# Feed forward and mixing as one program per engine, with half of each norm's sum added by GpSimd

### What is the reference?

```python
# end of stage three: y is the residual, F = 1024
y2 = rmsnorm(y, ff_norm_w)
y = y + jax.nn.silu(y2 @ ff_w1) * (y2 @ ff_w3) @ ff_w2
x = _layernorm(x + y)

# stage four, C = 256
x_prev = jnp.concatenate([jnp.zeros((B, 1, C), x.dtype), x[:, :-1, :]], axis=1)
xr = mu_r * x + (1.0 - mu_r) * x_prev
xk = mu_k * x + (1.0 - mu_k) * x_prev
r = jax.nn.sigmoid(jnp.einsum('btc,dc->btd', xr, W_r))
k = jnp.einsum('btc,dc->btd', xk, W_k)
k_act = jnp.square(jax.nn.relu(k))
out = r * jnp.einsum('btc,dc->btd', k_act, W_v)
x = _layernorm(x + out)
```

### What was edited?

The two functions become one, with one set of semaphores and no barrier between them. VectorE computes the mixed inputs of mixing's first block ahead of the last block's residual sum; TensorE goes from the last down products to mixing's products, and the last layer norm of the feed forward is laid among the products of mixing's first block. The mixed inputs take the buffers of `mid` and `x_old`, and the mixing's products take the feed forward's PSUM banks. In all three norms GpSimd first adds the two channel halves (128x512 each) in SBUF, and TensorE multiplies the sum once instead of each half. The mean of the block before moves on TensorE from behind the Wr products to ahead of them. The bodies of the mixing's functions on VectorE are otherwise as before. The diff, without the old function's body:

```diff
         with x_in_sbuf("x_last") as x, ExitStack() as last:
             weights = [last.enter_context(nc.sbuf_tensor("mix_" + w, [P, KD, D], F32)) for w in ("wr", "wk", "wv")]
             mu = last.enter_context(nc.sbuf_tensor("mu", [P, 2 * KD], F32))
-            delta_feed_forward(nc, io, x, list(zip(weights + [mu], ("mix_wr", "mix_wk", "mix_wv", "mu"))), ones)
-            nc.all_engine_barrier()
-            channel_mix(nc, io, x, weights, mu, ones)
+            feed_forward_and_mix(nc, io, x, weights, mu, ones)
...
@@ -92,7 +90,7 @@
 
 
 
-    def __init__(self, nc, ctx, name, ones, centred=True):
+    def __init__(self, nc, ctx, name, ones, centred=True, folded=False):
         self.nc, self.name, self.ones, self.centred = nc, name, ones, centred
         sem = lambda s: ctx.semaphore(f"{name}_{s}")
         self.mean_ready, self.centre_ready = sem("mean_ready"), sem("centre_ready")
@@ -103,7 +101,14 @@
             return ctx.enter_context(nc.sbuf_tensor(f"{name}_{part}", shape, F32))
 
         self.square, self.centre = sb("square", [P, KD, BLK]), sb("centre", [P, KD, BLK])
+        if folded:
+            self.z_sum_ready, self.square_sum_ready = sem("z_sum_ready"), sem("square_sum_ready")
+        if folded is True:
+            self.sums_in(ctx)
         self.std, self.rstd, self.eps = sb("std", [P, BLK]), sb("rstd", [P, BLK]), sb("eps", [P, 1])
+
+    def sums_in(self, scope):
+        self.z_sum, self.square_sum = (scope.enter_context(self.nc.sbuf_tensor(f"{self.name}_{part}", [P, BLK], F32)) for part in ("z_sum", "square_sum"))
 
     def tensor_mean(self, pe, z, z_ready, z_value, mean_psum):
         pe.wait_ge(z_ready, z_value + START)
@@ -116,6 +121,24 @@
         for k in range(KD):
             mm = self.nc.tensor.matmul(var_psum, self.ones[:], self.square[:, k], start=(k == 0), stop=(k == KD - 1))
         mm.then_inc(self.var_ready, 1)
+
+    def pool_sum(self, pool, n, z, z_ready):
+        pool.wait_ge(z_ready, n + 1 + START)
+        pool.wait_ge(self.mean_ready, n + START)
+        self.nc.gpsimd.tensor_tensor(self.z_sum[:], z[:, 0], z[:, 1], ALU.add).then_inc(self.z_sum_ready, 1)
+
+    def pool_square(self, pool, n):
+        pool.wait_ge(self.square_ready, n + 1 + START)
+        pool.wait_ge(self.var_ready, n + START)
+        self.nc.gpsimd.tensor_tensor(self.square_sum[:], self.square[:, 0], self.square[:, 1], ALU.add).then_inc(self.square_sum_ready, 1)
+
+    def tensor_mean_of_sum(self, pe, n, mean_psum):
+        pe.wait_ge(self.z_sum_ready, n + 1 + START)
+        self.nc.tensor.matmul(mean_psum, self.ones[:], self.z_sum[:], start=True, stop=True).then_inc(self.mean_ready, 1)
+
+    def tensor_var_of_sum(self, pe, n, var_psum):
+        pe.wait_ge(self.square_sum_ready, n + 1 + START)
+        self.nc.tensor.matmul(var_psum, self.ones[:], self.square_sum[:], start=True, stop=True).then_inc(self.var_ready, 1)
 
...
-def delta_feed_forward(nc, io, x, mix_weights, ones):
+def feed_forward_and_mix(nc, io, x, weights, mu, ones):
...
-        rms = Norm(nc, ctx, "f_rms", ones, centred=False)
-        norm = Norm(nc, ctx, "f_norm", ones)
+        rms = Norm(nc, ctx, "f_rms", ones, centred=False, folded=True)
+        norm = Norm(nc, ctx, "f_norm", ones, folded=True)
...
+        wr, wk, wv = weights
+        step = sb("mix_step", [P, KD, BLK])
+        xr2, xk2 = ([t[:, j] for j in range(2)] for t in (mid, x_old))
+        r, k_relu, k_act = sb("mix_r", [P, KD, BLK]), sb("k_relu", [P, KD, BLK]), sb("k_act", [P, KD, BLK])
+        mz, y = sb("mix_z", [P, KD, BLK]), sb("mix_y", [P, 2, KD, BLK])
+        mnorm = Norm(nc, ctx, "mix_norm", ones, folded=True)
+        r_ps, k_ps, v_ps = gate_ps, up_ps, acc
+        step_ready, xk_ready, xr_ready = sem("mix_step_ready"), sem("xk_ready"), sem("xr_ready")
+        k_done, r_done, v_done = sem("mix_k_done"), sem("mix_r_done"), sem("mix_v_done")
+        relu_ready, r_ready, k_act_ready, gated, mz_ready = sem("relu_ready"), sem("mix_r_ready"), sem("k_act_ready"), sem("gated"), sem("mix_z_ready")
+        stored = [sem("out_stored0"), sem("out_stored1")]
...
@@ -2117,22 +2151,46 @@
                 sp.dma_start(w3[:], io["f_w3"]).then_inc(up_in, 16)
                 sp.dma_start(w2[:], io["f_w2"]).then_inc(down_in, 16)
                 tokens_in(1)
-                for dst, name in mix_weights:
+                for dst, name in zip(weights + [mu], ("mix_wr", "mix_wk", "mix_wv", "mu")):
                     sp.dma_start(dst[:], io[name]).then_inc(mix_in, 16)
                 for n in range(2, BLOCKS):
                     sp.wait_ge(sum_ready[n % 2], n // 2 + START)
                     tokens_in(n)
-                sp.wait_ge(mix_in, 16 * len(mix_weights) + START)
+                for n in range(BLOCKS):
+                    sp.wait_ge(mnorm.done, n + 1 + START)
+                    sp.dma_start(io["out"][:, :, n // NBLK, (n % NBLK) * BLK:(n % NBLK + 1) * BLK], y[:, n % 2]).then_inc(stored[n % 2], 16)
+                for half in range(2):
+                    sp.wait_ge(stored[half], 16 * (BLOCKS // 2) + START)
 
             @block.gpsimd
             def _(pool):
                 nc.gpsimd.memset(norm.eps[:], 1e-5).then_inc(eps_ready, 1)
+                nc.gpsimd.memset(mnorm.eps[:], 1e-5).then_inc(eps_ready, 1)
                 nc.gpsimd.memset(x[:, :, :, 0:PAD], 0.0).then_inc(padded, 1)
                 nc.gpsimd.memset(rms.eps[:], 1e-6).then_inc(eps_ready, 1)
+                rms.pool_square(pool, 0)
+                for n in range(BLOCKS):
+                    if n:
+                        norm.pool_sum(pool, n - 1, z, z_ready)
+                        norm.pool_square(pool, n - 1)
+                    if n + 1 < BLOCKS:
+                        rms.pool_square(pool, n + 1)
+                norm.pool_sum(pool, BLOCKS - 1, z, z_ready)
+                for n in range(BLOCKS):
+                    if n:
+                        mnorm.pool_sum(pool, n - 1, mz, mz_ready)
+                    pool.wait_ge(relu_ready, n + 1 + START)
+                    nc.gpsimd.tensor_tensor(k_act[:], k_relu[:], k_relu[:], ALU.mult).then_inc(k_act_ready, 1)
+                    if n:
+                        mnorm.pool_square(pool, n - 1)
+                    else:
+                        norm.pool_square(pool, BLOCKS - 1)
+                mnorm.pool_sum(pool, BLOCKS - 1, mz, mz_ready)
+                mnorm.pool_square(pool, BLOCKS - 1)
 
             @block.tensor
             def _(pe):
-                rms.tensor_var(pe, 0, var_ps[:])
+                rms.tensor_var_of_sum(pe, 0, var_ps[:])
                 pe.wait_ge(up_in, 16 * 2 + START)
                 for n in range(BLOCKS):
                     pe.wait_ge(y2_ready, KD * n + KD + START)
@@ -2145,23 +2203,51 @@
                                 mm = nc.tensor.matmul(dst[m % 2][:], w[:, k, P * m:P * m + P], y2[:, k], start=(k == 0), stop=(k == KD - 1))
                             mm.then_inc(done, 1)
                         if n and m == 0:
-                            norm.tensor_mean(pe, z, z_ready, n, mean_ps[:])
+                            norm.tensor_mean_of_sum(pe, n - 1, mean_ps[:])
                         if n and m == 2:
-                            norm.tensor_var(pe, n - 1, var_ps[:])
+                            norm.tensor_var_of_sum(pe, n - 1, var_ps[:])
                     if n == 0:
                         pe.wait_ge(down_in, 16 + START)
                     for f in range(KF):
                         pe.wait_ge(hidden_ready, KF * n + (f + 1) + START)
                         if f == KF - 3 and n + 1 < BLOCKS:
-                            rms.tensor_var(pe, n + 1, var_ps[:])
+                            rms.tensor_var_of_sum(pe, n + 1, var_ps[:])
                         for m in range(KD):
                             mm = nc.tensor.matmul(acc[m][:], w2[:, f, P * m:P * m + P], hidden[:, f], start=(f == 0), stop=(f == KF - 1))
                     mm.then_inc(down_done, 1)
-                norm.tensor(pe, BLOCKS - 1, z, z_ready, BLOCKS, mean_ps[:], var_ps[:])
+                def product(dst, w, src, done):
+                    for m in range(KD):
+                        for k in range(KD):
+                            mm = nc.tensor.matmul(dst[m][:], w[:, k, P * m:P * m + P], src[:, k], start=(k == 0), stop=(k == KD - 1))
+                    mm.then_inc(done, 1)
+
+                pe.wait_ge(mix_in, 16 * (len(weights) + 1) + START)
+                for n in range(BLOCKS):
+                    pe.wait_ge(xk_ready, KD * (n + 1) + START)
+                    pe.wait_ge(relu_ready, n + START)
+                    product(k_ps, wk, xk2[n % 2], k_done)
+                    if n == 0:
+                        norm.tensor_mean_of_sum(pe, BLOCKS - 1, mean_ps[:])
+                    else:
+                        pe.wait_ge(norm.centre_ready, BLOCKS + START)
+                        mnorm.tensor_mean_of_sum(pe, n - 1, mean_ps[:])
+                    pe.wait_ge(xr_ready, KD * (n + 1) + START)
```

(128 more changed lines are left out.)

### What does the profiler show before the change?

The page is one execution under the profiler, slowest core; times in us unless marked ns, Lnnn a source line. Parts: engine busy times, 40 slices in busy tenths (PEclk is TensorE's granted clock), DMA queues, the critical chain, the costliest instruction groups (busy, mean ns, idle before and its releaser), DMA issues. The chain is left out here.

```text
span 4442.0 us, 148097 instructions
## 1 busy us (share of the span) xinstructions
PE 3924.3 (88%) x66004; PEld 2652.0 (60%) x66005; DVE 2307.5 (52%) x3463; ACT 1933.2 (44%) x2831; POOL 1450.9 (33%) x1335
## 2 busy tenths in 40 slices
PE   8999798986898864999999999899999999889988
PEld 4433243334345534888788788788787888734433
DVE  4434453443311143766666766666666766624338
ACT  2333223332111113666666666566565666622224
POOL 0000000000400023666666666566565666500001
PEclk9999899996899986999999999999999999989999
DMA  3000000004101122000000000000000000010001
GB/s 124 5 0 0 4 15 0 1 0 179 40 11 37 38 76 78 10 9 11 11 8 11 11 7 11 10 9 11 11 8 11 11 7 11 10 66 28 19 0 38
DMA packets 76179, 105.32 MB, mean 24 GB/s; under 512 B 7408, under 2 KB 58416, under 8 KB 73264
## 3 DMA queue, kind: packets, MB, share of 16 engines
q1 hardware_dynamic: 65328, 73.54, 4.8%
q10 hardware_dynamic: 7168, 14.17, 0.8%
q0 software_dynamic: 3072, 8.39, 0.6%
HBM read 68.16 MB, written 27.92 MB: 22 GB/s over the span
## 5 line engine op out<-in xcount | busy, mean ns | idle before, releaser
L661 POOL MEMSET c_zeros<- 128x256 f32 x1 | 0.3, 311 | 1052.1 <-POOLq L51 1052.1
L1552 DVE TENSOR_TENSOR d_rhs_lv<-d_qk,d_ex 128x256 f32<-128x256 f32 x386 | 262.8, 733 | 0.0
L2145 PE MATMUL f_bank<-f_y,f_w 128*128 128x512 f32 x512 | 225.8, 597 | 15.4 <-DVE f_y L2190 15.4
L1207 POOL TENSOR_TENSOR d_lhs_diag<-d_kb,d_ex 128x512 f32<-128x512 f32 x65 | 147.4, 2268 | 118.8 <-ACT d_exs L1344 114.3
L2145 PEld LDWEIGHTS f_bank<-f_y,f_w 128*128 128x128 f32 x512 | 97.3, 191 | 142.2 <-issue 125.9
L1581 DVE COPY_PREDICATED d_UQ<-d_level_masks,d_Z 128x256 f32<-128x256 uint32 x256 | 99.2, 439 | 151.6 <-issue 115.5
L1224 POOL TENSOR_TENSOR d_MMi<-d_MM,d_masks 128x512 f32<-128x512 f32 x64 | 81.8, 1278 | 244.6 <-ACT d_MM L1348 244.6
L1810 PE MATMUL d_f<-d_wv,d_h 128*64 128x512 f32 x512 | 130.0, 605 | 30.4 <-DVE d_qk L1539 30.2
L1211 POOL TENSOR_TENSOR d_lhs_lv<-d_kb,d_ex 128x256 f32<-128x256 f32 x193 | 151.1, 796 | 0.0
L1241 POOL TENSOR_TENSOR d_kqG<-d_qk,d_exs 128x1024 f32<-128x1024 f32 x64 | 150.8, 2357 | 0.0
L912 DVE TENSOR_TENSOR c_r_hid<-c_r_sl,c_bank 128x512 f32<-128x512 f32 x40 | 27.5, 687 | 234.5 <-PE c_bank L835 127.0
(11 more groups left out here) (373 smaller groups left out, 10536.8 us busy)
## 6 DMA issues: line engine op xcount, KB each, us to landing
sorted_in<-c_zeros SPq DMA_DIRECT2D x1, 5248.0 KB, 27.0
c_r_in<-sorted_in SPq DMA_DIRECT2D x40, 128.0 KB, 2.0
sorted_out<-c_r_y ACTq DMA_DIRECT2D x40, 128.0 KB, 1.7
c_gate<-in_expert_gate SPq DMA_DIRECT2D x9, 512.0 KB, 13.8
c_up<-in_expert_up SPq DMA_DIRECT2D x9, 512.0 KB, 14.6
c_down<-in_expert_down SPq DMA_DIRECT2D x9, 512.0 KB, 14.9
d_xb<-x SPq DMA_DIRECT2D x34, 128.0 KB, 2.7
d_x_res<-x SPq DMA_DIRECT2D x33, 128.0 KB, 2.5
```

The costliest lines, as they stand in the source:

```text
L1207: nc.gpsimd.tensor_tensor(lhs_diag[:], kb2[p][:, c], ex[:, 4], ALU.mult)
L1552: last = nc.vector.tensor_tensor(rhs_lv[:, l, :, j].rearrange("p h (m t) -> p h m t", t=half), blocks(qk2[p][:, c, :, j], half)[:, :, :, 1 ...
L2145: mm = nc.tensor.matmul(dst[m % 2][:], w[:, k, P * m:P * m + P], y2[:, k], start=(k == 0), stop=(k == KD - 1))
```

### How fast was the old version?

| | us |
|---|---|
| median of 3 runs | 4448.15 (4445.75 to 4448.66) |
| the profiled execution, its own time | 4443.86 |
| its span in the trace | 4442.0 |
| TensorE busy, of the span | 3924.3 (88%) |
| VectorE busy | 2307.5 (52%) |
| ScalarE busy | 1933.2 (44%) |
| GpSimd busy | 1450.9 (33%) |

### What happened to the run time?

The edit saved 0.77% of the run time.

The kernel took 4414.16 us (median of 4 runs, 4410.03 to 4420.54) against 4448.4 us before (4445.75 to 4452.9). The ratio is 0.9923, 95% interval 0.991 to 0.9935: 34 us faster, inside the forecast range of 4399 to 4419 us but 6 us above the forecast 4408 us. The profiled execution has a span of 4409.3 us, 32.7 us less than before.

What follows compares the result with a forecast made beforehand. The prediction took TensorE to bound both stages, with VectorE becoming mixing's limit after folding. Feed forward 18, seam 14, mixing 7 and head and tail 1 summed to 40 us saved, so 4408 us, range 4399 to 4419 us.

Steps and rivals of the forecast that it cites:

- Feed forward: Seven steady feed-forward blocks: three folded sums a block each give back 0.86 us where TensorE is the limit, 18 us.
- the 1.26 us wait for the feed forward's next input: Each feed-forward block: TensorE's idle time waiting for y2 stays, since the chain behind the rms sum is unchanged.
- Seam: From TensorE's last down product to mixing: 19.5 us of gap and low clock saved, 5 us given back, net 14 us.
- The stall: Seam: last norm's reciprocal and output (4.6 us) precede block 0's gate on VectorE, and TensorE needs its mean sooner; 5 us.
- GpSimd's add of 128x512: Feed forward: the add should take about 1 us, inside the 3.4 us of products ahead of each mean.
- Mixing: Seven mixing blocks: TensorE's 13.7 us would fold to 12.0, but VectorE becomes the limit; 1.0 us a block, 7 us.
- its cycle: VectorE's work per mixing block: 12.6 us, including mix_y stretched to 1.73 us; GpSimd's added sums may stretch it more.
- Head and tail: Start and end: one sum each at low clock minus GpSimd's add, 0.7 us each.

### Why was the prediction right, and which term was mis-sized?

The cause of the 34 us is two gains. In the feed forward TensorE is the limit, and each norm sum there costs it two instructions instead of four because GpSimd has added the two halves: 18 us. At the seam, the stretch from the last down product of the feed forward to the Wv products of mixing's block 1, mixing starts at once and not after the last norm, the barrier and mixing's first inputs: 14 us. The rest of mixing gives only 2.4 us, since VectorE is the limit there. Each of the two was run alone. Fusion without GpSimd's adds took 4432.8 us (ratio to before 0.9969, interval 0.9959 to 0.998), the adds without fusion 4426.1 us (0.9954, 0.9938 to 0.9971): 15 and 21.5 us, together 36, beside the measured 34. How much of the seam's 14 us each of the barrier, the exposed norm and the wait for the inputs is worth was not run.

Point by point:

- Feed forward, forecast 18 us from 21 sums at 0.86 us each: 18.2 us measured in the trace, and 18.2 us with the adds alone. The step holds. The sums were ready in time, 7 us ahead for the rms norm, and the 1.26 us wait for the feed forward's next input stayed, as forecast.
- Seam, forecast net 14 us: 14.4 us measured, and 14.0 us with the fusion alone. The stall was forecast at 5 us, because VectorE does the last norm's reciprocal and output ahead of block 0's gate. That wait was 2.96 us, and 2.08 us with the fusion alone; 1.06 us more, which the forecast did not name, TensorE waited for GpSimd's sum of the last norm's squares, whose add took 1.91 us instead of 1.26 behind an instruction of VectorE. That the net agrees so closely is partly luck: the forecast left out that the last norm's two sums, which stood in the gap before, now take 1.7 us among TensorE's products, and the stall that was 1.0 us smaller and the 0.8 us that the mean taken in mixing's block 1 gives back make up for it. The clock stayed at 2.4 GHz through those waits, where before the 18 us gap had left mixing's first products at a mean granted clock of 0.68.
- GpSimd's add of 128x512, estimated at 1 us: 1.26 us. It stood nowhere on the path in the feed forward, where TensorE waited for none of these adds, so the miss cost nothing there.
- Mixing, forecast 7 us from 1.0 us a block: 2.4 us measured over the six blocks from block 1 to block 7, 0.4 us a block (the seventh block of the forecast lies in the stretch of the seam). **This is the step that failed**, and by its size only. That VectorE would become the limit was right: it was busy 13.1 us of a 13.3 us block, and TensorE was idle 1.5 us of it. But its cycle was taken as 12.6 us, what it had been before, and the forecast 1.0 us a block is the 1.1 us up to it: it named that GpSimd's new adds may stretch VectorE's work and left 0.1 us for it. GpSimd's sum of the squares starts in the same moment as VectorE's making of xk, the mixed input of the Wk products, and that pair of instructions takes 2.48 us instead of 1.42. The norm's output, `mix_y`, came down from 1.73 us to between 1.23 and 1.35 us in five of the six blocks, so the cycle grew by 0.7 us net, to 13.3 us. With that one sum given back to TensorE, xk took 1.42 us again and the block 12.88 us: shorter than with the change although TensorE had 0.86 us more to do. Folding this sum was a small loss inside the change, 2.7 us over six blocks in the traces; by the median times the two kernels (4408.7 and 4414.2 us) are not told apart.
- That TensorE waits 1.0 to 1.5 us a block for GpSimd's sum of z is no cause. With the mean moved behind the Wr products that wait was gone and the block still took 13.26 us.
- Head and tail, forecast 1.4 us together: about 0. Two instructions instead of four at the low clock save about 1.4 us (2.08 against 3.50 us for the last sum of squares), and GpSimd's add of 1.26 us ahead of them takes it back.
- In the parts that the change touches the trace shows 34.9 us of the forecast 40. Mixing fell short by 4.6 us and the head and tail by 1.1 us, and the feed forward and the seam gave 0.6 us more. By the medians the shortfall is 6 us. The stages ahead, which the change doesn't touch, ended 2.2 us later in the profiled run than before, and anywhere within 6.6 us among six kernels with the same code there: that is scatter, and it has no part in the explanation.

The Trainium skill, "SBUF — State Buffer", section "SBUF: two separate sides", says that GpSimd and VectorE have one pair of SBUF ports in common, that a VectorE operation with two SBUF inputs needs it against a GpSimd operation that reads SBUF, and that whichever starts second is blocked for the whole instruction of the first. The trace agrees: the first of the two xk instructions took up to 1.81 us where it takes 0.75 alone; GpSimd's 1.26 us and then its own work would be 2.01 us, 0.2 us more than measured. The reciprocal, with one SBUF input, took 3.35 us with and without GpSimd's sum of z beside it.

### What carries over to other kernels?

Folding work off TensorE pays its full instruction time only where TensorE is the limit; look at the next engine's idle time in the same stretch first, since it caps the gain (here 1.11 us of 1.72). When the work goes to GpSimd, add to VectorE's cycle the length of every GpSimd instruction that will start beside a VectorE instruction with two SBUF inputs (here an add of 1.26 us cost 1.06 us), or leave that piece where it was; beside the reciprocal an add cost nothing here. And an exposed tail of one stage can be laid among the first products of the next if the inputs of its first block don't depend on the last one; what runs ahead of the first gate then decides how much of it is given back.

### What did the runs show of the hardware?

- GpSimd and VectorE delay each other by about what is left of the instruction that started first. xk's first instruction went from 0.75 to 1.81 us beside a 1.26 us add. With the squares' sum back on TensorE, k_act went from 1.89 to 2.56 us behind the last 0.80 us of `mix_y`, and `mix_step` from 1.22 to 1.60 us behind the last 0.53 us of k_act. The reciprocal (3.35 us, beside the sum of z) and the centring, which reads PSUM (1.22 us, beside k_act in that same kernel), took the same time beside GpSimd as alone.
- GpSimd's add of 128x512 from two different halves took 1.26 us and its square of 128x1024, one tile read as both inputs, 1.89 us: 2.5 and 1.8 ns for each element of a partition. Whether the second input or a fixed cost makes the difference was not run.
- TensorE kept its full granted clock over waits of 1.06 and 2.96 us at the seam. In the kernel before, the mean granted clock was 0.81 in an 18 us stretch with 4.2 us of work, and 0.68 in the 5.2 us behind it.
